# Flamingo block, attention of layer 1: another order of scores, output copies and maxima within a step

### What does this kernel compute?

```python
x = layer_norm(x, g_norm); q = x @ Wq
k, v = split(context @ Wkv, 2)          # then 16 heads of 64
k, v = concat([nk, k]), concat([nv, v]) # null key and value: 129 keys
sim  = einsum('bhid,bhjd->bhij', q * sqrt_scale, k * sqrt_scale)
attn = softmax(where(mask, sim, max_neg))
out  = einsum('bhij,bhjd->bhid', attn, v) @ Wout
x    = x + tanh(g_xattn[1]) * layer_norm(out, g_out)
```

### What was edited?

TensorE issues the scores of unit n after the query chunk, the output projection and the null values, just ahead of the values of unit n-3. ScalarE copies the query chunk first, then the layer's output, then the attention output of unit n-3 (before: of n-4), then the null probabilities, and then takes the exponents of unit n. VectorE does the layer-norm work right after the copy of the transposed probabilities, then the denominators of unit n-1, and the maxima of unit n last. The copies and norms that come once in a pair move one step earlier, the copy of the null probabilities to the step of its transposes.

```diff
-        PNT_AT, NULL_AT, Y_AT, STATS_AT, X3_AT, XN4_AT = 9, 10, 12, 13, 15, 16
+        PNT_AT, NULL_AT, Y_AT, STATS_AT, X3_AT, XN4_AT = 9, 10, 11, 12, 14, 15
@@ ScalarE
             for n in range(LAST + 1):
+                if q_chunk(n):
+                    q_chunk_evac(*q_chunk(n))
                 t = pair_at(n, Y_AT)
                 if t is not None:
                     y_evac(t)
-                if live(n - WO_LAG):
-                    o_evac(n - WO_LAG)
-                t = pair_at(n, NULL_AT)
+                if live(n - T_LAG):
+                    o_evac(n - T_LAG)
+                t = pair_at(n, PNT_AT)
                 if t is not None:
                     pn_evac(t)
-                if q_chunk(n):
-                    q_chunk_evac(*q_chunk(n))
                 if live(n):
                     exponents(n)
@@ TensorE
                 if live(n - T_LAG):
                     p_transposes(n - T_LAG)
-                if live(n) and n > 0:
-                    scores(n)
                 if q_chunk(n):
...
                     null_transposes(t)
+                if live(n) and n > 0:
+                    scores(n)
                 if live(n - T_LAG):
@@ VectorE
                 if live(n - T_LAG):
                     p_evac(n - T_LAG)
-                if live(n):
-                    maxima(n)
-                if live(n - 1):
-                    denominators(n - 1)
                 t = pair_at(n, STATS_AT)
                 if t is not None:
                     out_norm(t)
...
                 if t is not None:
                     next_norm(t)
+                if live(n - 1):
+                    denominators(n - 1)
+                if live(n):
+                    maxima(n)
```

### What did one profiled run look like?

How to read it: one execution, slowest core, us unless ns; L and a number is a source line. 1 busy time by engine, 2 the same in 40 slices (tenths; PEclk the granted TensorE clock), 3 DMA queues, 4 the chain that set the end, 5 groups by cost and what they waited for, 6 DMA issues and landing times.

```text
span 394.3 us, 8109 instructions
## 1 busy us (share of the span) xinstructions
PE 335.3 (85%) x2511; PEld 248.1 (63%) x2516; DVE 257.5 (65%) x750; ACT 238.4 (60%) x837; POOL 151.0 (38%) x253
## 2 busy tenths in 40 slices
PE   2899898899899677999999999999999998717232
PEld 1487475585487365777777777787777776504022
DVE  2857467557637554655867758586685868555975
ACT  1646956837736744776776767667677666316370
POOL 3122143232141212643655646455554545333013
PEclk9979999969968969999999999999999999957955
DMA  8820000000000020000000000000000000000003
GB/s 202 225 57 0 21 2 2 20 0 0 0 0 0 0 55 0 2 0 2 3 2 2 2 0 3 2 1 2 2 2 2 2 0 3 2 0 0 0 0 108
DMA packets 12484, 7.15 MB, mean 18 GB/s; under 512 B 3809, under 2 KB 12001, under 8 KB 12449
## 3 DMA queue, kind: packets, MB, share of 16 engines
q1 hardware_dynamic: 11728, 6.51, 6.4%
q10 hardware_dynamic: 720, 0.20, 0.2%
HBM read 5.66 MB, written 1.05 MB: 17 GB/s over the span
## 4 chain that ended last, share of the span: by engine, by line
PE 65%; DVE 19%; issue 5%; POOL 4%; ACT 4%; DMA 1%; DVEq 1%; ACTq 0%; POOLq 0%
PE psum L858 13%; PE psum L966 9%; PE psum L1152 9%; PE psum L862 7%; PE psum L1166 7%; PE psum L864 4%; PE psum L863 4%; DVE work L1371 2%; POOL rstd L480 2%; PE psum L996 2%; DVE hgm L1624 2%; DVE st L1362 2%; PE psum L1053 2%; DVE KT L1621 2%; PE psum L1060 1%
## 5 line engine op out<-in xcount | busy, mean ns | idle before, releaser
L801 ACT ACTIVATE work<-psum,nmx 128x129 f32<-128x129 f32 x256 | 84.6, 389 | 9.4 <-DVE nmx L1518 9.4
L858 PE MATMUL psum<-ident,work 128*128 128x128 f32 (+2 forms) x416 | 69.8, 296 | 13.2 <-DVE work L1371 4.5
L1512 DVE COPY work<-psum 128x512 f32<-128x512 f32 x64 | 43.9, 686 | 50.2 <-PE psum L858 49.6
L560 POOL TENSOR_TENSOR work<-work,rden 128x512 f32<-128x512 f32 x64 | 67.9, 1061 | 0.0
L858 PEld LDWEIGHTS psum<-ident,work 128*128 128x128 f32 (+2 forms) x416 | 47.9, 149 | 31.6 <-issue 15.8
L862 PE MATMUL psum<-split 128*128 128x256 f32 (+2 forms) x128 | 57.9, 453 | 0.1
L801 ACT ACTIVATION_READ_ACCUMULATOR work<-psum,nmx 128x1 f32 x256 | 51.1, 200 | 0.0
L792 ACT ACTIVATE work<-psum 128x256 f32<-128x256 f32 x56 | 21.5, 384 | 44.4 <-PE psum L864 44.4
L966 PE MATMUL psum<-KT,work 64*128 64x129 f32 x512 | 45.8, 297 | 2.0 <-DVE den L1528 1.3
L1518 DVE TENSOR_REDUCE nmx<-psum 128x4 f32<-128x516 f32 x64 | 44.3, 693 | 3.4 <-PE psum L966 3.4
L558 POOL TENSOR_TENSOR pnr<-work,rden 128x4 f32<-128x4 f32 x64 | 13.5, 212 | 83.5 <-DVE rden L1532 83.2
(11 more groups left out here) (180 smaller groups left out, 528.3 us busy)
## 6 DMA issues: line engine op xcount, KB each, us to landing
KT<-in_L_xattn_Wkv SPq DMA_DIRECT2D x2, 384.0 KB, 5.4
X<-in_x SPq DMA_DIRECT2D x1, 768.0 KB, 7.4
out_x<-X SPq DMA_DIRECT2D x3, 256.0 KB, 2.3
work<-in_ctx SPq DMA_DIRECT2D x3, 192.0 KB, 2.5
work<-in_L_xattn_Wq SPq DMA_DIRECT2D x1, 512.0 KB, 7.2
KT<-in_L_xattn_Wout SPq DMA_DIRECT2D x1, 512.0 KB, 5.3
work<-in_L_xattn_Wout SPq DMA_DIRECT2D x1, 512.0 KB, 4.2
X<-in_x SPq DMA_DIRECT2D x1, 256.0 KB, 2.8
```

What stands on the lines that cost most here:

```text
L560: pool.tensor_tensor(sx_[:, :, 0:S], sx_[:, :, 0:S], bcast(rden[n % 2][:, :], S), ALU.mult).then_inc(p_ready.sem, 1)
L801: ins = act.activation(Sx[n % 4][:, j, :], psum[:, here, (j // 2) * K1:(j // 2 + 1) * K1], ACT.Exp, bias=nmx[n % 2][:, j:j + 1], accum_out ...
L858: return pe.transpose(dst, src, ident[0:m, 0:m])
L1512: dve.tensor_copy(PTs[m % 2], bank[4]).then_inc(pt_out.sem, 1)
```

### How fast was the old version?

| what | value |
|---|---|
| median of 3 runs (lowest to highest) | 397.65 us (395.56 to 398.54) |
| the profiled execution: time, span | 396.1 us, 394.3 us |
| TensorE busy, share of the span | 335.3 us, 85% |
| VectorE, ScalarE, GpSimd busy | 257.5, 238.4, 151.0 us |
| TensorE busy from 320 to 345 us | 21.78 us |
| chain that ended last: TensorE, VectorE, GpSimd, ScalarE | 65%, 19%, 4%, 4% |

### Faster or slower?

The kernel now needs 2.0% more time.

The changed kernel took 405.35 us, the kernel before 396.53 us in the same comparison: a ratio of 1.020, 95% interval 1.016 to 1.024, so about 2% slower. (The profiled execution of the changed kernel, 409.56 us with a span of 407.8 us, was a slow one.

What follows compares the result with a forecast made beforehand. TensorE sets the pace, but VectorE's closed loop with ScalarE delays values: 6 to 12 us over six pairs plus 1 to 2 us in the drain, less 2 to 4 us at the ends, about 7 us slower: 404.5 us, between 397 and 411.5.

Steps and rivals of the forecast that it cites:

- The path: In the loop: VectorE tied to ScalarE, layer-norm work ahead of denominators, late transposed-score copies, values waiting; 6 to 12 us over six pairs.
- a loop of some 2.55 us: Exponents, denominators, next maxima, next exponents on ScalarE and VectorE; with hand-overs it fits TensorE's 2.81 us step with little to spare.
- late copies of the transposes: VectorE's copy of the transposed scores comes late and the values wait: 1 to 2 us per pair.
- The step by GpSimd: Denominators wait behind the output norm (1.76 us), GpSimd's normalisation (1.24 us) and root (0.97 us) behind them, then the residual.
- Nothing to gain: Where TensorE is always busy (40.00 of 40.00 us, 240 to 280 us), steps stay about 2.81 us; no work is removed.
- 1 to 2 us more per pair: In the loop, the values wait for VectorE's late copy; over six pairs 6 to 12 us.
- The 1 to 2 us more that it gave the drain: Late copies and waiting values cost 1 to 2 us more in the drain, besides the six pairs.
- The gain of 2 to 4 us at the ends of the loop: At the loop's end (TensorE busy 21.78 of 25 us, 320 to 345 us) and first steps, 2 to 4 us gained.
- The other side: The faster outcome: time falls to about 393.5 us; faster by over 1% given chance 0.12.
- strongest way to a faster kernel: Queues absorb the norm work, earlier output copies remove drain waits for ScalarE: about 393.5 us; over 1% faster, chance 0.12.

### Why the prediction held, and where its reasons did not

**What made the kernel slower.** VectorE does the layer-norm work of a pair ahead of the denominators and maxima. With that work moved behind them and everything else as changed, the kernel took 394.28 us (ratio 0.989 to the kernel before) instead of 405.35 us (1.020); with VectorE's part alone put into the kernel before, it took 421.38 us instead of 396.82 us. That this work also comes one step of the pair earlier is not the cause, for it does so in the variant with 394.28 us too. Exponents, denominators, next maxima and next exponents form a loop of ScalarE and VectorE, and what VectorE puts between exponents and maxima lengthens it: in a variant where the denominators came first, then the layer-norm work, then the maxima, the loop took 2.47 us without such work and 3.79 us with the residual. TensorE's step is 2.62 us, so the loop has almost no slack, and three pieces of layer-norm work in eight steps can't be caught up. TensorE then waits for denominators (7.3 us in all) and for the copy of the transposes (7.0 us). A pair of eight steps takes 24.80 us instead of 23.40 us; six pairs took 8.6 us more, some 0.7 us of it in two pairs where TensorE's granted clock dipped, and the times differ by 8.8 us.

**The path was named rightly.** The prediction said that VectorE would be tied to ScalarE in a loop of some 2.55 us with little to spare, that the layer-norm work would stand in it, and that the values would wait for late copies of the transposes. The loop measured 2.47 us, and the values waited 7.0 us in all, about 1 us per pair. As much again, 7.3 us, TensorE waited for the denominators, which free its score banks; the prediction didn't name that wait.

**The step by GpSimd was there, but set little.** The prediction had the denominators wait behind the output norm, GpSimd's normalisation and root behind them, and the residual behind the root. The trace shows it so, 8.3 us of waits for the root ahead of the residual and 8.1 us ahead of the next norm. But with the denominators moved ahead of the layer-norm work these waits fell to 0.6 and 1.1 us, a pair took only 0.38 us less (24.42 us), and the time was 405.24 us, the same. The layer-norm work alone, between exponents and maxima, makes the loop nearly as long as the detour by GpSimd does.

**"Nothing to gain" where TensorE is always busy: wrong.** The prediction took TensorE's time per step for fixed, since no work of it is removed. TensorE's new order shortened the undisturbed step from 2.82 to 2.62 us, and with TensorE's part put back in the changed kernel it was 2.82 us again: from the transposes to the next group it now takes 0.41 us (to the query chunk) instead of 0.58 us (to the scores). A pair without waits would take 3.26 + 6 x 2.62 + 2.84 = 21.82 us. So a gain of 1.6 us per pair against 23.40 us lay in the change, and was missed.

**Two errors that cancel.** The prediction expected 1 to 2 us more per pair, from waits of the values. Above the 21.82 us of its own new floor the changed kernel has 2.98 us; less the gain that was missed, 1.40 us remain, which lay in the range by luck as much as by reason. How large the loss is without that gain was measured: with TensorE's part put back in the changed kernel, so that the step is 2.82 us as the prediction took it, a pair took 25.50 us, 2.1 us more than before, and the kernel 411.55 us (3.5% slower), at the upper edge of the stated range (411.5 us) instead of its middle. The 1 to 2 us more that it gave the drain came to 0.4 us (from the values of unit 55 to those of unit 63: 21.7 us before, 22.1 us after). The gain of 2 to 4 us at the ends of the loop did not come, although TensorE's waits there for ScalarE's copy of the output fell from 2.2 to 0.5 us.

**The other side.** The prediction's strongest way to a faster kernel, that the queues absorb the layer-norm work, failed for this order; with that work moved last, the rest of the change does give 394.28 us, about 1% less than before. The parts can't be judged singly: TensorE's late scores alone, without ScalarE's earlier copy, took 463.51 us, and VectorE's old order with the rest of the change gave 394.08 us, though VectorE there waits 35.8 us for the late scores. Why the best of these orders still has 22.59 us in a pair and not 21.82 us was not pursued; its trace names 6.0 us of waits of the values for VectorE's copies.

### What carries over to other kernels?

When engines run fixed lists, look for closed loops between them (exponents, denominators, maxima, exponents) and put work that comes once in a while outside of the loop, behind the instruction that the other engine waits for; a large wait in such a loop may have a substitute, so take it away before it is called the cause. An engine that is busy all of the time can still have a shorter step in another order: compare the starts of its groups, not its busy share. And parts of a reordering on several engines belong together: one part alone can cost far more than the whole.

### What did the runs show of the hardware?

TensorE's step depends on which groups follow each other. The gain of 0.20 us lies almost whole at one place: from the start of the transposes to the start of the next group it is 0.41 us when that is a query chunk and 0.58 us when it is the scores, while in such a step the scores take 0.65 us and the output projection 0.53 us to the next group in both orders. The rows give the shapes: transposes, query chunks and output projections load 128x128, scores 64x128, values 128x64. In the old order a step changes the shape four times (transposes, scores, query chunk, values, transposes), in the new order three times, as scores and values are neighbours. The Trainium skill, "TensorEngine Tiling (Array Packing)", section "Key Properties", says that a change of tiling mode drains TensorE. The traces do not bear out that this makes the 0.20 us: at the end of the loop, where no query chunks are left, the new order saves a change of shape too, and the step took 2.43 us (values at 336.13 and 338.56 us) instead of 2.46 us (321.97 and 324.43 us), at full clock in both kernels. And there an output projection of the same shape began 0.55 us after the transposes:

```profile
336.72 0.66 PE L858 MATMUL psum<-ident,work 128*128 128x128 f32 x4
337.27 0.71 PE L1166 MATMUL psum<-work 128*128 128x128 f32 x4
```

Why a query chunk can follow the transposes sooner than scores or an output projection stays open.

VectorE's second operation of the output norm took 0.99 us for its two instructions before, while GpSimd was normalising (237.58 to 238.62 us in the timeline), and 0.61 us in the changed kernel, where GpSimd's normalisation began only at 243.94 us. The Trainium skill, "SBUF — State Buffer", section "SBUF: two separate sides", says that VectorE instructions with two SBUF inputs and GpSimd instructions that read SBUF share a port pair that one of them holds for a whole instruction; the two lengths agree with that. The residual shows it the other way round: its two instructions took 0.60 us in the kernel before and 1.27 us at 246.08 us in the changed kernel, where GpSimd was at work from 246.00 to 246.40 us and from 246.48 to 247.21 us.
